# A vision tokenizer with attention and a routed feed-forward layer: loads in another order, the dense expert's low parts on TensorE, and operands put into PSUM earlier

### Which function is being tuned?

```python
# tokenizer: x (128,3,84,84) -> 36 patches, 4 windows of 9; C = 256
pe  = conv2d(x, conv_w, stride=14)
red = pe.mean over each 3x3 window
q   = ln(red, q_g, q_b) @ wq ;  kv = ln(win, kv_g, kv_b) @ wkv
local = red + softmax(q k) v @ proj_w + proj_b            # 4 tokens
gq  = ln(class_emb, gq_g, gq_b) @ gwq
cls = class_emb + softmax(gq gk) gv @ gproj_w + gproj_b   # gk, gv of ln(local) @ gwkv
h   = concat([local @ mod_w + mod_b, cls])                # 5 tokens
# attention with relative bias over the 5 tokens, 16 heads
h   = ln(h + softmax((h Wq + bq)(h Wk + bk) / 4 + rel)(h Wv + bv))
# feed-forward: top 2 of 8 experts
out = ln(h + sum over top 2 of p_e * (relu(h W1_e + b1_e) W2_e + b2_e))
```

### What was edited?

- SyncE issues its loads by the step that uses them, each group with a semaphore of its own; the lines of the second image half are issued among them; the first image lines go second.
- `kv_bias` moves from step 0 to step 6 and `split_wkv` from step 0 to 1; the class query moves from step 8 to 16.
- The low parts of the dense expert's weights are made by TensorE as `ident @ raw - ident @ hi` in PSUM and copied by ScalarE: four in steps 39 to 45, four after the steps. POOL's subtraction goes.
- Both bias matmuls of a token's query, key and value products are issued before the turned token is waited for.
- The class token's scores against the older keys are computed when its query has been copied; those against its own key come behind, all on DVE.
- `begin_sums` puts the five tokens into their PSUM sums before the softmax.
- The unused matmuls: 12 and 16 at the start, none in steps 52 and 53, 10 in place of 28 after the steps.
- The last window's token and its products move up one step, the third window's pairs one step back; the sum of the class row and `gproj_b` moves from window 0 to window 1.

```diff
-        WARM_BANK = 3
+        WARM_BANK = 2
+        LOW_BANK = (3, 4)
...
-        TOKEN_STEP = (26, 35, 43, 52)
+        TOKEN_STEP = (26, 35, 43, 51)
...
-        QKV_STEP = (38, 40, 45, 53)
-        PAIR_STEP = (47, 48, 50, 56)
-        WARM = {48: 4, 50: 4, 51: 4, 52: 6, 53: 6, 54: 4, 56: 4, 57: 4}
-        WARM_ATTEND = 28
-        CLASSQ = 8
+        QKV_STEP = (38, 40, 45, 52)
+        PAIR_STEP = (47, 48, 51, 56)
+        WARM = {48: 4, 50: 4, 51: 4, 54: 4, 56: 4, 57: 4}
+        WARM_ATTEND = 10
+        WARM_START = 12
+        WARM_SPLIT = 16
+        CLASSQ = 16
+        BIAS_STEP = 6
...
+        LOW_STEP = (39, 41, 43, 45)
...
             load(conv_raw[:], conv_w.rearrange("(h o) c y x -> o h (c y x)", o=P), first_loaded)
+            load_lines(0, 0)
...
+            load_row("q_g", q_g, query_loaded)
+            load_row("q_b", q_b, query_loaded)
+            load_weight(wq_sb[:], wq, query_loaded)
+            load_row("proj_b", proj_b, proj_loaded)
+            load_weight(proj_sb[:], proj_w, proj_loaded)
+            load_row("class", class_emb, class_loaded)
+            load_row("gq_g", gq_g, class_loaded)
+            load_row("gq_b", gq_b, class_loaded)
+            load_weight(gwq_sb[:], gwq, class_loaded)
+            load_weight(gwk_sb[:], gwkv[:, 0:C], class_loaded)
+            for r in range(CS):
+
+                sp.wait_ge(patches_gathered, NP + CS * r + CS)
+                load_lines(1, r)
+            load_row("gkv_g", gkv_g, gkv_loaded)
...
+            load_row("gproj_b", gproj_b, gproj_loaded)
+            load_weight(gproj_sb[:], gproj_w, gproj_loaded)
...
+            def copy_low(j):
+
+                act.wait_ge(low_made, j + 1)
+                _, _, lo = piece(j)
+                src = psum[:, LOW_BANK[j % 2], :]
+                if j >= J // 2:
+                    src = src.rearrange("p (k c) -> p k c", k=2)
+                nc.scalar.activation(lo(0), src, ACT.Copy).then_inc(low_copied, 1)
...
+            copy_low(4)
+            copy_low(5)
             act.wait_ge(shifted, NW + 2)
             nc.scalar.activation(att_s[:, 2], att_s[:, 1], ACT.Exp).then_inc(exp_done, 1)
+            copy_low(6)
+            copy_low(7)
...
+                elif part == 0:
+                    if w == 0:
+                        pe.wait_ge(qkv_loaded, 16 * 6)
                     pe.wait_ge(result_copied, i - 1)
...
+                    nc.tensor.matmul(psum[:, bank, 0:C], ident[:], row["qkv_b"][:, 0:C], start=True, stop=False)
+                    pe.wait_ge(result_copied, i)
+                    nc.tensor.matmul(psum[:, RESULT_BANK[(i + 1) % 2], 0:2 * C], ident[:], row["qkv_b"][:, C:3 * C],
                                      start=True, stop=False)
                 pe.wait_ge(turn_copied, ti + 1)
...
+            def weight_low(j):
+
+                raw, hi, _ = piece(j)
+                pe.wait_ge(w_hi_done, j + 1)
+                if j == 0:
+                    pe.wait_ge(minus_ident_made, 1)
+                    pe.wait_ge(sumsq_done, NT)
+                if j >= 2:
+                    pe.wait_ge(low_copied, j - 1)
+                nc.tensor.matmul(psum[:, LOW_BANK[j % 2], :], ident[:], raw, start=True, stop=False)
+                nc.tensor.matmul(psum[:, LOW_BANK[j % 2], :], minus_ident[:], hi(0), start=False, stop=True
+                                 ).then_inc(low_made, 1)
...
-                if s == CLASSQ:
-                    pe.wait_ge(late_loaded, 16 * LATE)
...
+            begin_sums()
+            for j in range(len(LOW_STEP), J):
+                weight_low(j)
+            keep_warm(WARM_ATTEND, TURN_BANK)
             sum_tokens(0)
...
                     if s == RED_STEP[w]:
+                        if w == 1:
+                            pool.wait_ge(class_loaded, 16 * 5)
+                            pool.wait_ge(gproj_loaded, 16 * 2)
+                            link(nc.gpsimd.tensor_tensor(row["gproj_b"][:], row["gproj_b"][:], row["class"][:], ALU.add))
...
-                if SPLIT0 <= s < SPLIT0 + J:
-                    j = s - SPLIT0
-                    raw, hi, lo = piece(j)
-                    pool.wait_ge(w_hi_done, j + 1)
-                    nc.gpsimd.tensor_tensor(lo(0), raw, hi(0).bitcast(F32), ALU.subtract).then_inc(pool_lo_done, 1)
...
+            def score_class():
+
+                by_head = prod.rearrange("p n (h d) -> p n h d", h=H16)
+                dve.wait_ge(result_copied, copied("qkv", NW, 0))
+                dve.wait_ge(pairs_scored, NW)
+                settle()
+                link(V.tensor_tensor(prod[:, 0:NW, :], akv[:, 1:T, 0:C],
+                                     aq[:, NW, :].unsqueeze(1).broadcast_to([P, NW, C]), ALU.mult))
+                settle()
+                link(V.tensor_reduce(att_raw[:, NW, :, 1:T].rearrange("p h j -> p j h"), by_head[:, 0:NW], AX_X, ALU.add))
+                dve.wait_ge(result_copied, copied("qkv", NW, 1))
+                link(V.tensor_tensor(prod[:, NW:NW + T, :], aq[:], akv[:, 0, 0:C].unsqueeze(1).broadcast_to([P, T, C]),
+                                     ALU.mult))
+                settle()
+                V.tensor_reduce(att_raw[:, :, :, 0], by_head[:, NW:NW + T], AX_X, ALU.add).then_inc(pairs_scored, 1)
```

More of the change, by code:

```diff
@@ L231, in build @@
         wkv_loaded = sem("wkv_loaded")
-        late_loaded = sem("late_loaded")
+        query_loaded = sem("query_loaded")
+        class_loaded = sem("class_loaded")
+        proj_loaded = sem("proj_loaded")
+        gkv_loaded = sem("gkv_loaded")
+        mod_loaded = sem("mod_loaded")
+        gproj_loaded = sem("gproj_loaded")
+        qkv_loaded = sem("qkv_loaded")
+        gate_loaded = sem("gate_loaded")
+        rel_loaded = sem("rel_loaded")
         lines_loaded = [sem(f"lines_loaded_{r}") for r in range(CS)]
@@ L305, in build @@
         pool_lo_done = sem("pool_lo_done")
+        minus_ident_made = sem("minus_ident_made")
+        low_made = sem("low_made")
+        low_copied = sem("low_copied")
         dense_added = sem("dense_added")
@@ L370, in build @@
                     result_order.append((kind, w, 1))
+            if s == BIAS_STEP:
+                result_order.append(("kv_bias", 0, 0))
             turn_order += extras(s)
@@ L439, in load, with load_row, load_weight @@
                 sp.dma_start(dst, src).then_inc(which, 16)
+            def load_row(name, src, which):
+                load(row[name][:], src.partition_broadcast(P), which)
+            def load_weight(dst, src, which):
+                load(dst, src.rearrange("(k p) n -> p k n", p=P), which)
             load(conv_raw[:], conv_w.rearrange("(h o) c y x -> o h (c y x)", o=P), first_loaded)
+            load_lines(0, 0)
             load(rows_in[0:E * J], b1.rearrange("e (j p) -> (e j) p", p=P), early_loaded)
@@ L448, in _ @@
             load_lines(0, 2)
[L449 to L456, removed]
@@ new lines, in _ @@
+            load_weight(gwv_sb[:, :, H8:], gwkv[:, C:2 * C], gkv_loaded)
+            load_row("mod_b", mod_b, mod_loaded)
+            load_weight(mod_sb[:], mod_w, mod_loaded)
+            for n, (weight, bias) in enumerate(((aWq, abq), (aWk, abk), (aWv, abv))):
+                load_weight(qkv_w[:, :, n * C:(n + 1) * C], weight, qkv_loaded)
+                load(row["qkv_b"][:, n * C:(n + 1) * C], bias.partition_broadcast(P), qkv_loaded)
+            load_row("gproj_b", gproj_b, gproj_loaded)
@@ L460, in _ @@
+            load_weight(gproj_sb[:], gproj_w, gproj_loaded)
+            load_row("bg", bg, gate_loaded)
+            load_weight(wg_sb[:], Wg, gate_loaded)
+            load(rel_rows[:], rel[:, 0:2 * T - 1].partition_broadcast(P), rel_loaded)
             sp.wait_ge(zeros_made, 1)
@@ L546, in _ @@
                                      bias=conv_mean[0:K, 1, k:k + 1]).then_inc(conv_hi_done, 1)
+            act.wait_ge(cols_turned, 1)
+            nc.scalar.activation(cols[:], psum[:, RESULT_BANK[0], 0:E * J + 2 * KC], ACT.Copy).then_inc(cols_copied, 1)
             def patch_highs(t):
@@ L594, in copy_result @@
                                          ).then_inc(result_copied, 1)
+                elif kind == "kv_bias":
+                    nc.scalar.activation(kv_bias[:], src, ACT.Copy).then_inc(result_copied, 1)
                 elif kind == "gquery":
@@ L621, in _ @@
                         copy_result(kind, w, 1)
+                if s == BIAS_STEP:
+                    copy_result("kv_bias", 0, 0)
                 for item in extras(s):
@@ L632, in _ @@
                     nc.scalar.activation(hi(0), raw, ACT.Copy).then_inc(w_hi_done, 1)
+                if s - 1 in LOW_STEP:
+                    copy_low(LOW_STEP.index(s - 1))
                 if s == GATT:
@@ L727, in _, with keep_warm @@
         def _(pe):
+            def keep_warm(n, bank=WARM_BANK):
+                for _ in range(n):
+                    nc.tensor.matmul(psum[:, bank, 0:P], ident[:], ident[:], start=True, stop=True)
             pe.wait_ge(ident_made, 1)
```

(65 more changed lines are left out.)

38 lines of the change are left out of this document (8 added, 30 removed).

### What did one profiled run look like?

How to read it: one execution, slowest core, us unless ns; L and a number is a source line. 1 busy time by engine, 2 the same in 40 slices (tenths; PEclk the granted TensorE clock), 3 DMA queues, 4 the chain that set the end, 5 groups by cost and what they waited for, 6 DMA issues and landing times.

```text
span 404.2 us, 6797 instructions
## 1 busy us (share of the span) xinstructions
PE 343.6 (85%) x2254; PEld 303.4 (75%) x2254; DVE 273.5 (68%) x590; ACT 176.6 (44%) x454; POOL 166.2 (41%) x187
## 2 busy tenths in 40 slices
PE   2999699998999989997687994989999999999500
PEld 2799698997898978885346783878998999988500
DVE  2732336976288545859898478777679999977245
ACT  2465355565455535554432200132346777664100
POOL 2343245655365354445642100435634434432073
PEclk9999899999899989999969996999999999999955
DMA  7989996350000000330131000001263656840033
GB/s 274 409 108 296 309 364 237 143 180 2 0 2 0 2 0 2 109 100 0 21 120 69 1 2 1 0 6 39 80 202 102 216 170 237 254 137 28 26 92 102
DMA packets 31158, 44.89 MB, mean 111 GB/s; under 512 B 3884, under 2 KB 25880, under 8 KB 31128
## 3 DMA queue, kind: packets, MB, share of 16 engines
q1 hardware_dynamic: 30168, 41.88, 32.5%
q0 software_dynamic: 960, 2.62, 2.2%
HBM read 34.02 MB, written 10.49 MB: 110 GB/s over the span
## 4 chain that ended last, share of the span: by engine, by line
PE 37%; issue 20%; DVE 14%; POOL 14%; SPq 8%; ACT 3%; DMA 3%; POOLq 0%; DVEq 0%
PE psum L847 14%; PE psum L772 11%; SPq L439 8%; POOL w_lo L1210 7%; PE psum L888 3%; PE psum L756 3%; POOL x_rows L1217 3%; PE psum L808 3%; POOL att_prod L1234 2%; DMA rel_rows<-in_L_attn_rel_emb_dram 2%; PE psum L854 1%; POOL rstd L1103 1%; PE psum L824 1%; ACT kv L591 1%; DMA att_prod<-y_rows,row_from 1%
## 5 line engine op out<-in xcount | busy, mean ns | idle before, releaser
L1295 DVE TENSOR_TENSOR patch_lo<-psum,patch_hi 126x384 fp32r<-126x384 f32 x72 | 32.0, 486 | 56.9 <-ACT patch_hi L554 56.9
L772 PE MATMUL psum<-conv_hi,patch_hi 126*128 126x258 f32 x180 | 55.6, 309 | 0.0
L1210 POOL TENSOR_TENSOR w_lo<-w_raw,w_hi 128x512 fp32r<-128x512 f32 x23 | 32.5, 1413 | 49.1 <-ACT w_hi L671 49.0
L772 PE MATMUL psum<-conv_hi,patch_lo 126*128 126x258 f32 x180 | 52.5, 291 | 0.0
L1113 POOL TENSOR_TENSOR redsum<-redsum,cen 128x258 f32<-128x258 f32 x32 | 25.0, 780 | 66.8 <-ACT cen L564 66.8
L772 PE MATMUL psum<-conv_lo,patch_hi 126*128 126x258 f32 x180 | 52.3, 291 | 0.0
L772 PEld LDWEIGHTS psum<-conv_lo,patch_hi 126*128 126x128 f32 x180 | 35.8, 199 | 0.0
L772 PEld LDWEIGHTS psum<-conv_hi,patch_hi 126*128 126x128 f32 x180 | 35.7, 198 | 0.0
L772 PEld LDWEIGHTS psum<-conv_hi,patch_lo 126*128 126x128 f32 x180 | 35.6, 198 | 0.0
L661 ACT ACTIVATE h_f<-psum,cols 128x256 f32<-128x256 f32 x48 | 22.8, 476 | 28.8 <-PE psum L985 23.9
L1744 DVE TENSOR_TENSOR h_lo<-h_f,h_hi 128x256 fp32r<-128x256 f32 x48 | 31.5, 657 | 1.7
(11 more groups left out here) (277 smaller groups left out, 976.6 us busy)
## 6 DMA issues: line engine op xcount, KB each, us to landing
w_raw<-in_L_ffn_W_dram SPq DMA_DIRECT2D x14, 1024.0 KB, 5.5
lines<-in_x_dram SPq DMA_DIRECT2D x6, 1764.0 KB, 10.2
x_rows<-zeros SPq DMA_DIRECT2D x1, 3712.0 KB, 17.4
y_rows<-zeros SPq DMA_DIRECT2D x1, 3072.0 KB, 21.9
x_block<-x_rows SPq DMA_DIRECT2D x6, 256.0 KB, 4.7
y_rows<-y_block SPq DMA_DIRECT2D x6, 256.0 KB, 5.9
out_dram<-h SPq DMA_DIRECT2D x5, 128.0 KB, 1.8
conv_raw<-in_L_tok_conv_w_dram SPq DMA_DIRECT2D x1, 588.0 KB, 4.0
```

Source lines behind the costliest of these rows:

```text
L772: last = nc.tensor.matmul(dst, p, w, start=(m == 0), stop=(m == len(passes) - 1))
L1210: nc.gpsimd.tensor_tensor(lo(u), raw, hi(u).bitcast(F32), ALU.subtract).then_inc(pool_lo_done, 1)
L1295: V.tensor_tensor(patch_lo[0:K, t % 2, a:b, :], psum[0:K, PATCH_BANK[(2 * t + g) % 3], 0:(b - a) * P].rearrange("p (k t) -> p k t", t=P), ...
```

### What were the times without the change?

| what | value |
|---|---|
| median of three runs | 404.92 us |
| profiled execution | 406.02 us, its span 404.2 us |
| busy: PE, DVE, ACT, POOL | 343.6, 273.5, 176.6, 166.2 us |
| 40 to 60 us: PE busy, granted clock | 16.95 of 20 us, 0.91 |
| 180 to 200 us: PE, DVE, POOL busy | 16.41, 17.47, 11.79 of 20 us |
| 200 to 210 us: PE, DVE, POOL busy; clock | 7.71, 9.69, 5.71 of 10 us; 0.66 |
| 240 to 250 us: PE, DVE busy; clock | 4.52, 9.11 of 10 us; 0.80 |
| `w_lo` on POOL, L1194, 180 to 215 us | 8 operations, 11.0 us |
| in the chain from 194 to 209 us, on DVE | L1337 1.61, L1316 1.42, L1318 1.37, L1491 1.40, L1384 1.37, L1377 1.69 us |

### What was expected?

TensorE was taken to set the pace to 180 us, VectorE alternating with short matmuls to 250 us, then TensorE's sums. Savings of 19.5 less 6 added gave 13.5 us off 404.9: 391.5 us, between 384 and 399.

### Did it help?

The kernel now needs 3.3% less time.

The changed kernel takes 390.38 us in the median of four runs (389.35 to 390.89) against 404.95 us beside it (402.77 to 405.34): 14.6 us less, a ratio of 0.9668 with a 95% interval of 0.9630 to 0.9707. The span of its profiled execution is 388.8 us against 404.2 us, 15.4 us less. POOL's busy time fell from 166.2 to 156.8 us and VectorE's from 273.5 to 267.7 us, while TensorE's rose from 343.6 to 344.7 us: the kernel does not do less on TensorE, it waits less.

A forecast was written before the change was run, and what follows sets the result against it.

The forecast's parts named there:

- loads: At step 8: loads by need save TensorE's 2.9 us wait and about 1.8 us of lower clock, 4.5 us.
- earlier image lines and the key bias: At the start: earlier image lines and no key bias in step 0 give perhaps 1 us.
- the class work and its stalls: Added: class keys on VectorE before the second window's query, 2 us; POOL's class row sum before patches, 1; stalls behind, 1.
- POOL's subtraction of the dense expert's low parts: While POOL made w_lo, L1316 took 1.42 us, without it 0.43; six slowed chain operations lose about 5 us together.
- The price of the low parts on TensorE: Added: TensorE's low parts, of which some 2 us stay on the path.
- 12 unused matmuls less: Before the last tokens: unused matmuls go (12 took 1.34 us, twice); with two late bias products, 3 us.
- bias products ahead of their token: Two late bias products of 0.86 us each leave the path; with the unused matmuls, 3 us, part being waited for anyway.
- older class scores first: Scores against older keys first save about 2 us of the four operations that end with L1416.
- The sums of attention: Sums lose a fifth of 10.8 us, 2 us; first ten matmuls may take 2.16 us instead of 4.49; 4 us together.
- late loads would stall POOL at step 19: Strongest way to slower: gproj and its row come late for POOL, patches stall, clock falls; part of ending at 410 us.
- the low parts would hold up the exponent on ScalarE: Second part of the strongest way to slower, which eats all gains and ends at 410 us; slower had chance 0.04.

### Why was the prediction right, and where its terms were off?

The prediction said 391.5 us; the kernel takes 390.38 us. The total gain, 13.5 forecast and 14.6 measured, was right, in part because misses cancelled. The forecast's terms up to the last patch's convolution add up to 1.5 us (loads 4.5, earlier image lines and the key bias 1, less 4 for the class work and its stalls), where the profiles of before and after are 4.3 us apart. Its terms behind the last patch add up to 12 us, where the profiles have 11.1. The gain has no single cause, but a largest one: POOL's subtraction of the dense expert's low parts no longer slows VectorE, which is worth 4 to 5 us.

**Main cause: VectorE no longer waits beside POOL's subtraction (forecast 5 us, right).** POOL's eight subtractions of 1.4 us in the mean made VectorE's two-input operations of 128x256 values take 1.4 us instead of 0.42. The six slowed operations of the chain took 8.9 us together and take 3.2 us now. With the dense expert's low parts moved to TensorE, the stretch from the last patch to the last window's summed values fell from 32.7 to 27.5 us. Putting only this part back cost 4.9 us in the whole time (395.26 against 390.38; 4.1 us by the ratios to the kernel before) and made the stretch 33.0 us. Doing only this part to the kernel before gave 4.3 us (400.98 against 405.26, with a wide interval of 0.5 to 7.8 us) and made it 27.4 us. The Trainium skill, "SBUF — State Buffer", section "Who interferes with whom", says that a VectorE instruction with two SBUF inputs contends with a GpSimd one that reads SBUF, and that the one issued first keeps the port to its end. The trace agrees: in the kernel before a 128x256 multiplication started at 198.68 us, 0.15 us after a POOL subtraction, and took 1.41 us, while a 128x768 multiplication that had started 0.8 us ahead of POOL's next one took its usual 0.96 us.

**The price of the low parts on TensorE (forecast 2 us, measured 1.2 and 1.5 us in one stretch).** With them on POOL, the stretch from summed values to the class token was 16.4 us instead of 17.6: in the changed kernel ScalarE copies a low part (0.59 us) ahead of the turned values, and TensorE comes 0.66 us late to turn them. In the kernel before with the low parts alone moved, the stretch grew from 18.7 to 20.2 us. Two more low parts, 1.1 us each, stand in the changed kernel's chain ahead of the summed values; their share in the 27.5 us of that stretch was not measured.

**The ending: 12 unused matmuls less, bias products ahead of their token, older class scores first (forecast 3 and 2 us, in the trace 2.4 and 1.8 us).** Undone together, they cost 2.4 us up to the class token and 1.8 us from there to the first weighed values. The whole time rose by 5.9 us, and 1.1 us of that lies between the first weighed values and the sending of the token rows, at a clock of 0.74 from 250 to 260 us instead of 0.83; with the low parts on POOL that stretch took 1.0 us more too, at 0.75, so this part is not the ending's alone. In the plain comparison of before and after, the gain up to the class token shows as only 1.0 us, since the low parts' price stands in the same stretch. Two readings of the forecast were off. The groups of 1.34 us that it called 12 matmuls are 12 records of six matmuls each, with the same time. And it let two late bias products of 0.86 us leave the path: the class token's one stands in the new chain too, 0.86 us at 222.60 us, ahead of the query's product. The three parts were undone only together, so what each is worth is not shown.

**The sums of attention (forecast 4 us, measured 3.2 us from the first weighed values to the rows sent).** The forecast had 2 us from the clock and 2 us from the tokens put in early. The clock gave its 2.1 us: with the tokens put in late but TensorE busy in the softmax, the five matmuls of the first sum took 2.43 us at a granted clock of 1.00, instead of 4.49 us at 0.53. The early tokens gave 1.1 us in the trace, because the 2 us that TensorE lost uncovered another limit: VectorE's products (4.30 us for three) and POOL's square roots. That term assumed that TensorE stays the pace setter once it is shortened. By time the kernel with late tokens (392.00 us) overlaps the changed one.

**The loads (forecast 5.5 us with the earlier lines and the key bias, the most mis-sized term).** By step 11 the changed kernel is 5.6 us ahead of the profile before (VectorE's first query operation at 55.1 instead of 60.7 us), which looks like the forecast. But that lead also holds the class query's work, which has moved to step 16, and that profile shows one execution. The kernel before with only the low parts moved has the same loads and the same one wait, and it had a wait of 1.7 us instead of 2.9 and a clock of 1.00 instead of 0.91 from 40 to 60 us. The old order and the wait put back into the changed kernel cost 2.6 us in the medians and 0.8 us by the ratios, again with a wait of 1.9 us and a clock of 1.00. Three profiles with the old loads and five with the new ones, taken at the copy of the 29th convolution, are 2.6 us apart in the mean. The step that failed took the wait and the clock of one execution (4.5 us) for what the kernel always pays. The 1 us from earlier lines and the key bias did not come either: the sixth patch is 1.2 us earlier than in the profile before, but the bias product (1.9 us at 34.8 us) now stands behind it, and the seventh is 0.6 us later.

**The class work at steps 16 to 20 (forecast 2 us for the keys, 1 us for POOL's sum, 1 us of stalls).** The keys make TensorE wait 3.0 us for the second window's query, and the lead shrinks from 5.6 us at step 11 to 3.6 us at step 19 and 2.7 us at step 28. POOL's added sum costs nothing that is seen: the longest wait for patches from 60 to 182 us is 0.7 us in both kernels. So the class work took 2.9 us of the lead where the forecast had 4 with the stalls. At the last patch the lead is 4.3 us again. 1.5 us of it is TensorE's clock, which falls behind the stall at 144 us in the kernel before and not in the changed one: the 15 matmuls of a convolution take 1.81 us instead of 2.80. That is luck as far as the profiles show, since in the kernel with the late tokens, which has the same code there, the clock fell too and the last patch came at 176.4 us.

**What no run took alone.** The unused matmuls at the start, the moves of the key bias and the class query, and those of the last window's token and the third window's pairs were undone in no run. The four undoings that were measured (low parts, ending, loads, early tokens) add up to 4.9, 5.9, 2.6 and 1.6 us, 15.0 in the medians against a gain of 14.6. The executions of these kernels spread over 1.4 to 4.2 us, so this leaves little for the rest but does not measure it.

**The other side.** The forecast feared that late loads would stall POOL at step 19 and that the low parts would hold up the exponent on ScalarE. Neither came: the longest wait for patches from 60 to 182 us is 0.7 us, and ScalarE starts the exponent 0.02 us after VectorE has shifted the scores.

### What carries over to other kernels?

Before a subtraction or copy is given to an idle POOL, look at the mean time of the same VectorE operation beside it and alone: here an operation of 0.42 us took 1.4, and POOL's 11 us of work off the path cost 4 to 5 us on it. A wait or a low clock read from one execution should be priced only after a second execution shows it too. When a leading engine is relieved, ask which engine leads next and by how much; the gain ends there (1.1 us of 2). An isolated filling must have the length of what it replaces: 0.22 us for each unused matmul, 50 instead of 30 of them cost 3 us.

### What did the runs show of the hardware that was not expected?

The clock around the same code differs between executions. From 40 to 60 us the kernel before had 0.91, and the same kernel with only the low parts of steps 38 and later moved had 1.00; their waits were 2.9 and 1.7 us. Around 145 us, behind the wait for the third window's query, the changed kernel and three variants with the same code there kept 1.00, and a fourth fell to 0.78 from 141 to 147 us, which made its next patch 1.5 us later.

At the sums of attention the clock went with the length of TensorE's wait just ahead of them. Behind waits of 5.5 and 5.6 us, in the kernel before and in the one with the low parts alone moved, the five matmuls of the first sum took 4.49 and 4.63 us at granted clocks of 0.53 and 0.50. Behind one of 2.4 us, in the changed kernel with the tokens put in late, they took 2.43 us at 1.00. The Trainium skill, "TensorE: Matmul & The Clock Gate", section "What's actually happening" of its Part 1, names 1.2 and 2.4 GHz as the two levels of TensorE's clock. The trace agrees with that ratio of two: 4.49 us for the first sum against 2.16 for the five equal matmuls of the next one, at a granted clock of 1.00.

The contention of VectorE and POOL depends on who starts first, and the second one waits for roughly what is left of the first: in the kernel before a 128x256 addition took 0.42 or 1.37 us, and a 128x256 multiplication that started 0.37 us behind a POOL subtraction of 1.26 us took 1.18 us. It is not only a matter of two inputs: VectorE's one-input 128x256 subtract-and-multiply took 1.36 us at 208.5 us in the changed kernel, 0.07 us behind a POOL product of 1.27 us. It also works the other way: POOL's square root of 128 values took 0.56 us by itself, and 1.74 us at 240.00 and 243.13 us in the changed kernel, each time begun 0.16 us behind one of VectorE's 1.48 us attention products. So some of this cost is still in the changed kernel, on its path.
